# Expert steps of two halves of 128 rows, each with its own expert

## The edit

A step still takes 256 rows, but as two halves of 128, each with its own expert and its own first row in the tables. Experts are filled up to multiples of 128 rows: at most 105 halves, so 53 steps. The hidden matmuls have 128 moving columns and run once for each half; the gelu runs once for each half, as its bias is the expert's; the output matmuls stay as many, ordered by half; rows and metadata are loaded in two transfers of 128 rows. As both halves of a step can hold the same node now, the add of the second half waits for that of the first. The number of steps is odd, and the ends of the loops change with it. `NH` is 106.

```diff
@@ -61,8 +61,10 @@
 HC = H // P
 FT = 256
 CAPR = NPAD + FT
-NF = (NPAD * 2 + NE * (FT - 1)) // FT
-assert NF % 2 == 0
+NHT = (NPAD * 2 + NE * (P - 1)) // P
+NF = -(-NHT // 2)
+NH = 2 * NF
+assert NF % 2 == 1
 FILLS, FILL = 42, 10
 assert FILLS * FILL * P >= NE * CAPR + FT
 META_P = 104
...
@@ -580,15 +582,15 @@
             def load_rows(f, slot):
-                r = sp.value_load(tab[0:1, 1, bass.ds(f, 1)], min_val=0, max_val=NE * CAPR)
-                sp.dma_start(xl[slot], xs_d[bass.ds(r, FT), :].rearrange("(h p) c -> p h c", p=P)
-                             ).then_inc(s_rows[slot], 16)
+                for h in range(2):
+                    r = sp.value_load(tab[0:1, 1, bass.ds(2 * f + h, 1)], min_val=0, max_val=NE * CAPR)
+                    sp.dma_start(xl[slot][:, h, :], xs_d[bass.ds(r, P), :]).then_inc(s_rows[slot], 16)
             def load_meta(f, slot):
                 sp.nop().then_inc(s_alone_sp, 1)
-                r = sp.value_load(tab[0:1, 1, bass.ds(f, 1)], min_val=0, max_val=NE * CAPR)
-                sp.dma_start(ml[slot][:, :, :], meta_d[bass.ds(r, FT), :].rearrange("(h p) c -> p h c", p=P)
-                             ).then_inc(s_meta[slot], 16)
+                for h in range(2):
+                    r = sp.value_load(tab[0:1, 1, bass.ds(2 * f + h, 1)], min_val=0, max_val=NE * CAPR)
+                    sp.dma_start(ml[slot][:, h, :], meta_d[bass.ds(r, P), :]).then_inc(s_meta[slot], 16)
             sp.wait_ge(s_t[1], NT)
             sp.wait_ge(s_acc[1], NT)
...
@@ -745,19 +746,23 @@
             for i in range(2):
                 pool.wait_ge(s_x1_out[i], 16 * even(NT)[i])
-            def add(f, slot, before=None):
-                pool.wait_ge(s_y, 2 * f + 2)
-                if before is not None:
-                    pool.wait_ge(s_add[1 - slot], before)
-                pool.nop().then_inc(s_alone_pool, 1)
+            def add(f, slot, i, before=None):
+
                 for h in range(2):
+                    pool.wait_ge(s_y, 2 * f + h + 1)
+                    if h:
+                        pool.wait_ge(s_add[slot], 32 * i + 16)
+                    elif before is not None:
+                        pool.wait_ge(s_add[1 - slot], before)
+                    pool.nop().then_inc(s_alone_pool, 1)
                     pool.indirect_dma_start(out, bass.IndirectOffsetOnAxis(ap=ml[slot][:, h, 0:1], axis=0),
                                             yt[slot][:, h, :], None, compute_op=ALU.add).then_inc(s_add[slot], 16)
-            add(0, 0)
-            add(1, 1, 32)
+            add(0, 0, 0)
+            add(1, 1, 0, 32)
             with pool.Fori(1, NF // 2) as i:
-                add(2 * i, 0, 32 * i)
-                add(2 * i + 1, 1, 32 * i + 32)
+                add(2 * i, 0, i, 32 * i)
+                add(2 * i + 1, 1, i, 32 * i + 32)
+            add(NF - 1, 0, NF // 2, 32 * (NF // 2))
             for i in range(2):
                 pool.wait_ge(s_add[i], 32 * even(NF)[i])
...
@@ -982,7 +987,7 @@
             for i in range(2):
-                act.wait_ge(s_rows[i], 16)
+                act.wait_ge(s_rows[i], 32)
             for e in range(EARLY + 2, NE):
                 act.dma_start(wts[:, e, :], split_d[e]).then_inc(s_late[e - EARLY], 16)
...
@@ -994,13 +999,14 @@
                 act.activation(xT[slot][:, 0:2, :], xtp[0], ACT.Copy).then_inc(s_xtc, 1)
             def step(f, slot, nxt=True, first=False):
-                e = act.value_load(tab[0:1, 0, bass.ds(f, 1)], min_val=0, max_val=NE - 1)
+                es = [act.value_load(tab[0:1, 0, bass.ds(2 * f + h, 1)], min_val=0, max_val=NE - 1) for h in range(2)]
                 for c in range(HC):
                     act.wait_ge(s_hid, HC * f + c + 1)
                     if not (first and c < 2):
                         act.wait_ge(s_g, HC * f + c - 1)
-                    act.activation(gel[c % 2], hps[c % 4][:, 0:FT], ACT.Gelu,
-                                   bias=eb1T[:, bass.ds(e, 1), c], scale=cc[:, 3:4]).then_inc(s_gel, 1)
+                    for h, e in enumerate(es):
+                        act.activation(gel[c % 2][:, h * P:(h + 1) * P], hps[c % 4][:, h * P:(h + 1) * P], ACT.Gelu,
+                                       bias=eb1T[:, bass.ds(e, 1), c], scale=cc[:, 3:4]).then_inc(s_gel, 1)
                     if nxt and c == XT_AT:
                         xt_copy(f + 1, 1 - slot)
             xt_copy(0, 0)
...
@@ -1248,29 +1255,31 @@
                                          ident[:, :], start=True, stop=True)
                 last.then_inc(s_xt, 1)
-            def hidden(f, c, slot, e, first=False):
+            def hidden(f, c, slot, es, first=False):
                 if not first:
-                    pe.wait_ge(s_gel, HC * f + c - 3)
-                n = 0
-                for k in range(KB):
-                    w = [wts[:, bass.ds(e, 1), o:o + P].rearrange("p a n -> p (a n)")
-                         for o in (k * 2048 + c * P, k * 2048 + 1024 + c * P)]
-                    for wa, rb in ((0, 0), (0, 1), (1, 0)):
-                        last = pe.matmul(hps[c % 4][:, 0:FT], w[wa], xT[slot][:, 2 * rb + k, :],
-                                         start=(n == 0), stop=(n == 5))
-                        n += 1
+                    pe.wait_ge(s_gel, 2 * (HC * f + c - 3))
+                for h, e in enumerate(es):
+                    n = 0
+                    rows = slice(h * P, (h + 1) * P)
+                    for k in range(KB):
+                        w = [wts[:, bass.ds(e, 1), o:o + P].rearrange("p a n -> p (a n)")
+                             for o in (k * 2048 + c * P, k * 2048 + 1024 + c * P)]
+                        for wa, rb in ((0, 0), (0, 1), (1, 0)):
+                            last = pe.matmul(hps[c % 4][:, rows], w[wa], xT[slot][:, 2 * rb + k, rows],
+                                             start=(n == 0), stop=(n == 5))
+                            n += 1
                 last.then_inc(s_hid, 1)
-            def output(f, c, slot, e, first=False):
+            def output(f, c, slot, es, first=False):
                 if c == 0 and not first:
                     pe.wait_ge(s_yh, 2 * f - 2)
                 pe.wait_ge(s_g, HC * f + c + 1)
                 for wb, parts in ((0, (0, 1)), (1, (0,))):
                     o = (2 + c // 4) * 2048 + wb * 1024 + (c % 4) * D
-                    w = wts[:, bass.ds(e, 1), o:o + D].rearrange("p a n -> p (a n)")
-                    for h in range(2):
+                    for h, e in enumerate(es):
+                        w = wts[:, bass.ds(e, 1), o:o + D].rearrange("p a n -> p (a n)")
                         for ga in parts:
                             last = pe.matmul(yps[slot][:, h, :], ghl[c % 4][:, ga, h * P:(h + 1) * P], w,
...
@@ -1279,13 +1288,13 @@
                 last.then_inc(s_mm2, 1)
-            before = pe.alloc_register("expert_before")
+            before = [pe.alloc_register(f"expert_before{h}") for h in range(2)]
             def step(f, slot, loads=None, nxt=True, prev=True, first=False, second=False):
-                ep = pe.snap(before, min_val=0, max_val=NE - 1) if prev else None
-                e = pe.value_load(tab[0:1, 0, bass.ds(f, 1)], min_val=0, max_val=NE - 1)
-                pe.wait_ge(s_exp, e + 1)
+                ep = [pe.snap(b, min_val=0, max_val=NE - 1) for b in before] if prev else None
+                e = [pe.value_load(tab[0:1, 0, bass.ds(2 * f + h, 1)], min_val=0, max_val=NE - 1) for h in range(2)]
+                pe.wait_ge(s_exp, e[1] + 1)
                 pe.wait_ge(s_xtc, 2 * f + 2)
                 for c in range(HC):
                     hidden(f, c, slot, e, first=first and c < 4)
...
@@ -1295,18 +1304,18 @@
                         output(f - 1, HC - LAG + c, 1 - slot, ep)
                     if nxt and c == XT_AT - 1:
                         turn_rows(f + 1, 1 - slot, loads)
-                pe.reg_mov(before, e)
-            turn_rows(0, 0, 16, first=True)
-            step(0, 0, 16, prev=False, first=True)
-            step(1, 1, 32, second=True)
-            with pe.Fori(1, NF // 2 - 1) as i:
-                step(2 * i, 0, 16 * i + 16)
-                step(2 * i + 1, 1, 16 * i + 32)
-            step(NF - 2, 0, 16 * (NF // 2))
-            step(NF - 1, 1, nxt=False)
-            e = pe.snap(before, min_val=0, max_val=NE - 1)
+                for h in range(2):
+                    pe.reg_mov(before[h], e[h])
+            turn_rows(0, 0, 32, first=True)
+            step(0, 0, 32, prev=False, first=True)
+            step(1, 1, 64, second=True)
+            with pe.Fori(1, NF // 2) as i:
+                step(2 * i, 0, 32 * i + 32)
+                step(2 * i + 1, 1, 32 * i + 64)
+            step(NF - 1, 0, nxt=False)
+            e = [pe.snap(b, min_val=0, max_val=NE - 1) for b in before]
             for c in range(HC - LAG, HC):
-                output(NF - 1, c, 1, e)
+                output(NF - 1, c, 0, e)
         @block.vector
...
@@ -1671,8 +1680,8 @@
```

(49 more changed lines are left out.)

## What the kernel has to compute

```python
x = x + _L0_gnn_ref(_layernorm(x), edge_index, ...)      # two SAGE layers, relu between
x = x + _L0_ffn_ref(_layernorm(x)[None], ...)[0]

# _L0_ffn_ref: B*L = 6250 rows, D = 256, H = 1024, E = 8
top_w, top_i = jax.lax.top_k(xf @ Wg + bg, 2)
top_w = jax.nn.softmax(top_w, axis=-1)
w_dense = jnp.sum(jax.nn.one_hot(top_i, E) * top_w[..., None], axis=1)
for e in range(E):
    h = jax.nn.gelu(xf @ W1[e] + b1[e], approximate=False)
    out = out + w_dense[:, e:e + 1] * (h @ W2[e] + b2[e])
```

## The kernel as it stood

| | |
|---|---|
| median of three runs | 2242.61 us (2241.05 to 2243.57) |
| profiled execution, its own time | 2244.27 us |
| its span | 2242.8 us |
| TensorE matmul (PE) busy | 2054.2 us, 92%, 21169 matmuls |
| VectorE (DVE), ScalarE (ACT), GpSimd (POOL) busy | 1482.8, 1110.8, 574.6 us |
| the expert steps, from the first turned rows to the last matmul | about 1606 to 2224 us |
| in 1800 to 1900 us: PE, weight loads (PEld), DVE, ACT, POOL busy | 100.00, 89.97, 79.48, 45.54, 29.33 us |
| in the same 100 us: granted TensorE clock; DMA | 1.00; 49 GB/s |

### Its profile

How to read it: one execution, slowest core, us unless ns; L and a number is a source line. 1 busy time by engine, 2 the same in 40 slices (tenths; PEclk the granted TensorE clock), 3 DMA queues, 4 the chain that set the end, 5 groups by cost and what they waited for, 6 DMA issues and landing times. The chain is left out here.

```text
span 2242.8 us, 64228 instructions
## 1 busy us (share of the span) xinstructions
PE 2054.2 (92%) x21169; PEld 1806.9 (81%) x21170; DVE 1482.8 (66%) x4192; ACT 1110.8 (50%) x2040; POOL 574.6 (26%) x475
## 2 busy tenths in 40 slices
PE   0179999999999999999999999999599999999996
PEld 0068888878888888888888888888389888888986
DVE  4886777787887777344444444444477777777775
ACT  5756666677776555233333333333244444444442
POOL 3610000045544000022233322223122222233222
PEclk9999999999999999999999999999699999999998
DMA  8336767478887544364554544554523333323332
GB/s 191 118 136 225 260 236 259 170 270 301 289 304 264 189 175 164 114 229 155 162 167 155 155 156 152 159 168 133 223 42 49 47 47 51 48 47 49 49 48 34
DMA packets 178545, 346.90 MB, mean 155 GB/s; under 512 B 39277, under 2 KB 150253, under 8 KB 165189
## 3 DMA queue, kind: packets, MB, share of 16 engines
q1 hardware_dynamic: 135637, 262.20, 35.5%
q0 software_dynamic: 35088, 67.25, 13.1%
q10 hardware_dynamic: 7776, 16.91, 2.0%
HBM read 164.28 MB, written 182.03 MB: 154 GB/s over the span
## 5 line engine op out<-in xcount | busy, mean ns | idle before, releaser
L1046 PE MATMUL bank<-arena 128*128 128x256 f16 x4802 | 1104.9, 273 | 0.0
L1044 PE MATMUL bank<-arena 128*128 128x257 f16 (+1 forms) x4802 | 1104.6, 273 | 0.0
L1044 PEld LDWEIGHTS bank<-arena 128*128 128x128 f16 x4802 | 468.7, 98 | 45.9
L1046 PEld LDWEIGHTS bank<-arena 128*128 128x128 f16 x4802 | 466.9, 97 | 45.7
L879 ACT ACTIVATE arena<-bank 128x392 f16<-128x392 f32 x784 | 376.9, 498 | 252.0 <-PE bank L1034 247.9
L1002 ACT ACTIVATE work<-bank,eb1T,cc 128x256 f32<-128x256 f32 x448 | 252.5, 564 | 330.4 <-PE bank L1260 329.8
L1260 PE MATMUL bank<-work,arena 128*128 128x256 f16 x2688 | 368.7, 274 | 2.7 <-ACT work L994 2.7
L1276 PE MATMUL bank<-arena,work 128*128 x2688 | 366.8, 273 | 0.0
L1034 PE MATMUL bank<-onehots 128*128 128x98 f16 x3136 | 272.1, 209 | 31.5 <-DVE onehots L1463 28.4
L754 POOL DMA_INDIRECT out_nodes<-work,ml x112 | 174.3, 1556 | 461.5 <-DVE work L1756 433.4
L1463 DVE TENSOR_TENSOR onehots<-iota,keyt 128x1024 f16<-128x1024 f16 x392 | 285.6, 728 | 6.4
(11 more groups left out here) (198 smaller groups left out, 1931.3 us busy)
## 6 DMA issues: line engine op xcount, KB each, us to landing
adj_d<-arena SPq DMA_DIRECT2D x47, 1568.0 KB, 5.5
arena<-adj_d SPq DMA_DIRECT2D x47, 1568.0 KB, 6.5
xs_d<-work SPq DMA_DIRECT2D x42, 1280.0 KB, 11.0
arena<-in_L_ffn_W SPq DMA_DIRECT2D x32, 512.0 KB, 4.6
work<-in_L_ffn_W POOLq DMA_DIRECT2D x32, 512.0 KB, 7.0
split_d<-work POOLq DMA_DIRECT2D x32, 512.0 KB, 6.9
work<-xs_d SPq DMA_DIRECT2D x56, 256.0 KB, 2.7
arena<-split_d ACTq DMA_DIRECT2D x5, 2048.0 KB, 12.9
```

The costliest lines, as they stand in the source:

```text
L1044: pe.matmul(into[:, 0:width], block, table[:, a, 0:width], start=(a == 0), stop=False, skip_group_check=True)
L1046: last = pe.matmul(into[:, 0:D], block, table[:, a, LO[layer]:LO[layer] + D], start=False, stop=(a == NT - 1), skip_group_check=True)
```

## On the chip

The kernel now needs 10.9% more time.

The changed kernel takes 2487.72 us (median of 4 runs, 2487.19 to 2488.9) against 2242.75 us before: ratio 1.109, 95% interval 1.108 to 1.111. The profiled execution took 2488.0 us, its span is 2486.5 us.

What follows compares the result with a forecast made beforehand. It took TensorE's matmuls to bound the expert steps, at 10.9 us a step. 2242.6 - 32.8 (three steps fewer) + 5 (half-width matmuls) + 2 (table) + 3 (adds at the end) = 2220 us, 2212 to 2241 in 8 cases of 10.

Steps and rivals of the forecast that it cites:

- Three steps fewer take 32.8 us off the path: Expert steps, bounded by TensorE: a step is 10.9 us of matmuls, so three fewer remove 32.8 us.
- The hidden layer's matmuls at half width cost 0.1 us a step: Hidden layer: 48 matmuls a step become 96 of half width with own weight loads, adding 0.1 us, 5 us in 53 steps.
- The address operations double from 32 to 64: TensorE's load queue: hidden-layer register operations of 46 ns double, 2.9 us in 10.9 us, mostly hidden during the output matmuls.
- The strongest way to the other side: Hidden chunk: operations and short matmuls don't overlap, 1.04 us rather than 0.66, 3.1 us more a step, about 2370 us; slower 0.11.
- The step table costs 2 us, the adds at the end 3: Ends: table grows from 56 to 106 entries, some 2 us; two more waits between output adds at the end, +3 us.
- ScalarE's and VectorE's work fits: Expert steps: ScalarE's gelu in two halves and VectorE's work fit behind the lag of three chunks.

## Afterwards

### Why the prediction was wrong

It said 2220 us, 1% faster; the kernel took 2487.7 us, 11% slower. A slower kernel had been given a chance of 0.11.

The main cause of the 245 us is the register arithmetic in TensorE's instruction stream. With two experts in a step an address taken from a register can't be shared by the halves, so a step has 96 such operations for 48, and each holds the stream 0.124 us. A step then needs about 16 us of instruction stream for 11 us of matmuls; it measured 16.24 us, and 10.92 before the change. With these operations taken out of the changed kernel (weights at fixed addresses, everything else left) it took 2261.5 us rather than 2487.7; with 32 of them added to the kernel before, and the same matmuls, that took 2347.9 us rather than 2243.2.

- **Three steps fewer take 32.8 us off the path.** Right, at the 10.92 us that a step measured before. With fixed addresses and one table read the change took 2230.8 us, 12.6 us less than before; the rest of the 32.8 went to the items below.
- **The hidden layer's matmuls at half width cost 0.1 us a step.** Right, 0.12 us (a group of 12 in 0.67 us, of 6 full ones in 0.655, eight groups a step). Halving them in the kernel before, with addresses shared, cost 18 us in all, a good half of it in front of the steps' first matmuls.
- **The address operations double from 32 to 64, at 46 ns make 2.9 us in 10.9, and mostly hide, since the queue runs ahead.** This is the step that failed, in three ways. First, the 46 ns are the time that the profile shows; the stream is held 124 ns. The Trainium skill (Perfetto Trace Analysis, Per-engine timelines) says that of an instruction which the sequencer carries out itself only its execution is reported, and not its wait or what follows. The trace agrees: 46 ns shown, 96 ns from its start to the next load. Second, the output layer's addresses double too, from 16 to 32, as its weights are now chosen inside the loop over halves; the diff showed it and the sum left it out. Third, running ahead only helps a stream that is faster than the array on average. The right question was the sum over a whole step, and before the change that was already 8.6 us of 10.9.
- **The head of a step**, the work in TensorE's stream between one step's matmuls and the next one's, wasn't priced. The second table read with its checks is 0.83 us; taking it out of the changed kernel gave 39 us, and taking it out of the one with fixed addresses 31 us.
- **The strongest way to the other side: matmuls and operations of a hidden chunk don't overlap, 12 x 0.056 + 8 x 0.046 us.** The right place, and the chunk's 1.04 us came out as measured, but by luck: it is 8 operations x 0.124 us and what little stands between the groups, and the short matmuls cost the stream next to nothing. The 2370 us given for it is a slip as well, since its own terms add up to about 2380. The 108 us that are still missing are the pause ahead of each step, 1.6 or some 2.2 us by turns in 53 steps, which it left out.
- **The step table costs 2 us, the adds at the end 3.** The table took 9.8 us for 7.4, and from the last matmul's end to the last add's start 10.5 us for 7.1. Right, and small.
- **ScalarE's and VectorE's work fits.** Right. With the gelu in halves and no address operations TensorE stood busy 99.6% of the stretch.

The Trainium skill (TensorE: Matmul & The Clock Gate, Back-to-back issue gap) gives about 81 ns for a load and matmul of 128 columns in a sustained stream. The trace disagrees: 12 take 0.67 us, 56 ns each, in the kernel before with halved matmuls as in the changed kernel with fixed addresses. By 81 ns the halved matmuls alone would add 96 x 0.025 = 2.4 us a step, an estimate by that page; halving them in the kernel before added 0.31.

The lower granted clock of the changed kernel, 0.94 on average in its steps, is no part of the cause. Four steps in a row, each from its first hidden matmul to the next step's:

```profile
1704.57:1720.52 15.95, 14.32 (x152) 11.96 (x152) 8.52 (x21) 6.93 (x17) 3.28 (x2) 0.89 0.17 26
1720.52:1737.06 16.54, 14.19 (x152) 11.17 (x153) 8.52 (x21) 6.93 (x17) 3.10 (x2) 1.00 0.25 38
1737.06:1753.01 15.95, 14.21 (x152) 11.21 (x152) 8.52 (x21) 6.93 (x17) 3.12 (x2) 1.00 0.18 30
1753.01:1769.52 16.51, 14.30 (x152) 12.05 (x152) 8.53 (x21) 6.93 (x17) 3.10 (x2) 0.90 0.23 35
```

A step of 15.95 us takes 15.95 at a granted clock of 0.89 as at 1.00, and one of the longer kind takes 16.51 us at 0.90 and 16.54 at 1.00. The two lengths take turns because every second head has the loop's branch in it. While the matmuls are slow the stream gets ahead, and afterwards 12 short ones take 0.67 us for a few groups until that lead is used up.

What stays open is why an operation that is shown with 46 ns holds the stream for 124. A version that keeps both experts of a step and has fewer address operations was not run.

### What to carry to other kernels

Before splitting matmuls or giving them addresses from registers, add up the instruction stream of one loop body, register operations, waits and table reads at the distance between their starts and not at their shown duration, and compare it with the array's time for the same body. A TensorE at 100% busy, as here before the change, says nothing about how near that second limit is. Here a saving of 5% in matmul work was bought with twice the address operations, and by the estimate of 8.6 us in 10.9 the second limit stood only 2 us a step away.

### What the runs showed of the hardware

- A register operation holds TensorE's stream 124 ns with one load and matmul behind it or with two (medians over 1378 and 1108 of them in the changed kernel); a run of loads and matmuls without any goes at 56 ns (128 columns) and 109 ns (256 columns), the array's pace.
- With few register operations in it, the stream was 14 to 16 loads and matmuls ahead of the array when a step's head began: with short matmuls 0.9 to 1.3 us. That hid a head with one table read but for 0 or 0.22 us, and left 0.47 or 1.0 us idle at one with two.
- With pauses of 1.6 to 2.2 us once a step the granted clock averaged 0.94; with pauses of 0.9 to 1.4 us and the same slow chunks it stayed at 1.00. It cost the changed kernel's steps no time (15.95 us at 0.89 and at 1.00).
